# Audio tower on one core: the router's product at the weighted sums' tiling, its transposes a turn later, its scatters spread over three steps

## The chip, the cores and the metric

The kernel runs on one core of one Trainium2 chip. The metric is the device time of one launch in microseconds, the median of the runs. A profile is one execution of its own, recorded by the hardware; all durations below come from that one.

## The reference, cut to what matters

The input is 64 sequences of 375 frames of 128 values. Everything is float32.

```
# 1. mixer: 4 recurrent layers over the frames, then pooling of two frames into one token
z0 = tanh(|core[0]| * X * X)
for i in range(4):
    X = tanh(X @ W_in[i] + b_in[i])
    z[i+1] = tanh((|core[i+1]| * X * X) @ W_out[i] + b_out[i])
h = mean over z[0..4], then mean of each two frames     # 187 tokens of 128 per sequence
# 2. attention with 8 heads on n = layernorm(h)
scores = n Q[h] n^T ; w = softmax(scores) ; h = h + (w n) V[h]
# 3. feed forward on x = layernorm(h)
logits = x @ gate_w.T                                    # 8 experts
idx = top-1 of logits                                    # softmax over one value: weight 1
y = silu(x w1[idx]) * (x w3[idx]) @ w2[idx] + gelu(x sw1) @ sw2
h = h + y
```

## The kernel before

**Passes.** The 64 sequences are worked on as 32 pairs. A pass `it` runs from -2 to 33 and holds twelve steps, `n` = 0 to 11 (`STEPS`). Five stages of different pairs share a pass: pair `a` = it+2 is in the mixer, `b` = it+1 in pooling, first normalization and queries, `c` = it in scores and softmax, `d` = it-1 at the end of attention and in the second normalization, `e` = it-2 in the router. Passes 4 to 27 are a hardware loop of two passes a turn; the others are written out. After the passes come the rest of the shared expert (`shared_up`, `shared_down`; a few of its blocks stand inside passes 32 and 33) and the 101 tiles of the routed experts.

**Order.** Every engine runs its own instructions in the order in which the code issues them: `step(it, par)` of each engine is a list by step number, and semaphores join the engines. There is no scheduler: where a call stands in `step` is where it runs on that engine.

**TensorE (PE) in one pass:** 16 mixer products (`mixer`, 374 columns), 12 score blocks (`scores_of`, two products of 187 columns), 12 blocks of probability transposes (`main_T`, `tails_T`), 8 query products (`queries`), the values, and two groups of weighted sums (`weighted`). These put four heads side by side: each stationary tile is 32 columns wide, and head j writes partitions 32j to 32j+31 of the bank `pv_ps`.

**The router around it.** `heads_T` transposes the attention output into `d_ps`; VectorE (DVE) adds it to the residual (`merge`, L784 to L793) and takes the statistics; GpSimd (POOL) computes the reciprocal root (`ve2`, `rstd2`, L563, L565); DVE writes the second normalized rows at step 9 (L944, three instructions, one per 128 rows); PE transposes them at step 10 (L1071, `bank<-ident,rows`); DVE copies them to `xn2T` at step 11 (L955); PE multiplies them with the router's weights at step 0 of the next pass (L1281, the rows stationary, the 8 columns of `gate_sb` moving); DVE copies the logits (L906), picks the expert (`choose`, L828 to L840, step 2); PE counts the ranks (`rank`, step 4); DVE turns them into places (`place_rows`, L849 to L861, step 5); POOL scatters the three blocks of rows to memory (L536), one at step 7 and two at step 10.

**POOL** also squares the mixer's values (`square`, L532), squares the input (L559) and adds up the layers (`z_sum`, L580, at steps 5, 8, 9 and 11, two halves each). **ScalarE (ACT)** applies tanh and exp and evacuates part of the transposes.

All banks are named `bank`, `side_ps` or `score_ps` in the profile: `bank` is any of `pT0_ps`, `pT1_ps`, `pv_ps`, `d_ps`, and `wide` and `prob` hold queries and probabilities.

## Time and profile before

| | before |
|---|---|
| median of 3 runs | 1549.77 us (1549.43 to 1549.98) |
| the profiled execution | 1549.68 us |
| its span, first to last instruction | 1547.9 us |
| PE busy | 1519.9 us (98%) |
| DVE busy | 1015.9 us (66%) |
| ACT busy | 931.2 us (60%) |
| POOL busy | 867.4 us (56%) |
| granted TensorE clock | 0.998 of full |

The span is what the profile's rows cover; the time of a run lies a little above it. A row of a timeline gives the start in us from the span's start, the length in us, the engine, the line, the operation, what it writes and reads, and how many instructions were merged into it. The length of a PE row runs on over the start of the next one, since matmuls are pipelined: what a product takes from the engine is the distance from its start to the next start. The same holds for DVE, whose records overlap the next one by about a tenth of a microsecond.

### The profile page before, as it was taken

How to read it: one execution, taken by the hardware profiler on the slowest of the kernel's cores; microseconds unless marked ns; L12 is line 12 of the kernel's file. 1: busy time of each engine (PE TensorE's matmuls, PEld its weight loads, DVE VectorE, ACT ScalarE, POOL GpSimd, SP SyncE). 2: the span in 40 equal slices, each digit the busy share in tenths (PEclk: the TensorE clock that was granted, in tenths of full speed). 3: DMA queues.
4: the chain of work that ended last, by engine and by line, in shares of the span. 5: the costliest groups of instructions: out<-in, count | busy, mean ns of one | idle time of the engine just before them, and what ended most of it. 6: DMA issues, size and time to landing. Idle time of an engine off the chain costs nothing.

```text
span 1547.9 us, 39518 instructions
## 1 busy us (share of the span) xinstructions
PE 1519.9 (98%) x11309; PEld 1280.6 (83%) x11310; DVE 1015.9 (66%) x2935; ACT 931.2 (60%) x2131; POOL 867.4 (56%) x1079
## 2 busy tenths in 40 slices
PE   6999999999999999999999999999999999999997
PEld 2788888888888888888888888888787799999997
DVE  4567777677777777777677777678411147777775
ACT  4666666666666666666666666665433345555553
POOL 4555666665666665666665666662220026666665
PEclk9999999999999999999999999999999999999999
DMA  3001000011000011000011000001374423333332
GB/s 128 11 21 36 26 27 27 27 36 35 25 25 27 27 36 35 25 25 27 25 38 35 25 25 27 26 30 52 116 218 126 111 57 46 48 48 47 48 47 28
DMA packets 88128, 71.57 MB, mean 46 GB/s; under 512 B 10112, under 2 KB 79744, under 8 KB 87936
## 3 DMA queue, kind: packets, MB, share of 16 engines
q1 hardware_dynamic: 69616, 57.48, 12.9%
q0 software_dynamic: 17872, 13.01, 5.8%
q8 instruction: 35, 0.57, 0.2%
q10 hardware_dynamic: 576, 0.27, 0.1%
q14 instruction: 29, 0.24, 0.1%
HBM read 39.28 MB, written 32.10 MB: 46 GB/s over the span
## 4 chain that ended last, share of the span: by engine, by line
PE 96%; DVE 2%; ACT 1%; issue 0%; DMA 0%; POOL 0%; POOLq 0%; SPq 0%; ACTq 0%; DVEq 0%
PE side_ps L1066 16%; PE score_ps L1130 15%; PE side_ps L1098 7%; PE bank L1313 6%; PE score_ps L1313 6%; PE bank L1217 5%; PE bank L1150 5%; PE bank L1066 5%; PE side_ps L1099 3%; PE bank L1168 3%; PE bank L1325 3%; PE side_ps L1325 3%; PE score_ps L1201 3%; PE side_ps L1201 3%; PE bank L1172 3%; PE bank L1151 2%
## 5 line engine op out<-in xcount | busy, mean ns | idle before, releaser
L532 POOL TENSOR_TENSOR sq<-xl 128x374 f32<-128x374 f32 x240 | 194.4, 810 | 209.6 <-ACT xl L643 209.1
L1130 PE MATMUL score_ps<-xnT,wide 128*128 128x187 f32 x1512 | 305.2, 324 | 0.0
L902 DVE TENSOR_REDUCE neg_max<-score_ps 128x2 f32<-128x374 f32 x378 | 204.9, 542 | 133.0 <-PE score_ps L1130 123.9
L1130 PEld LDWEIGHTS score_ps<-xnT,wide 128*128 128x128 f32 x1512 | 244.3, 188 | 38.8 <-issue 0.6
L815 DVE COPY wide<-side_ps 128x374 f32<-128x374 f32 x253 | 138.2, 546 | 120.0 <-PE side_ps L1099 114.0
L643 ACT ACTIVATE xl<-side_ps,b_in_sb 128x374 f32<-128x374 f32 x248 | 142.0, 573 | 105.6 <-PE side_ps L1066 102.6
L580 POOL TENSOR_TENSOR z_sum<-z_sum,z 128x374 f32<-128x374 f32 x192 | 186.3, 994 | 12.9 <-ACT z L643 12.8
L678 ACT ACTIVATE wide<-score_ps,neg_max 128x187 f32<-128x187 f32 x378 | 136.5, 414 | 44.2 <-DVE neg_max L902 44.0
L615 POOL DMA_INDIRECT out_rows<-h_raw,tile_ids x76 | 118.9, 1564 | 78.4 <-DVE h_raw L1034 65.1
L1066 PE MATMUL side_ps<-xl,w_in_sb 128*128 128x374 f32 x372 | 155.0, 498 | 0.1
L1098 PE MATMUL side_ps<-xnT,q_sb 128*128 128x256 f32 x506 | 151.2, 380 | 0.6 <-ACT xnT L670 0.6
L678 ACT ACTIVATE prob<-score_ps,neg_max 128x187 f32<-128x187 f32 (+1 forms) x378 | 136.2, 414 | 22.4 <-DVE neg_max L902 22.3
L609 POOL CAST tile_ids<-z 128x1 int32<-128x1 f32 x101 | 77.1, 763 | 125.9 <-DMA z<-sorted_rows 101.2
L536 POOL DMA_INDIRECT sorted_rows<-rows,place_i x96 | 102.3, 1066 | 79.2 <-DVE place_i L861 44.7
L653 ACT ACTIVATE pT<-bank 128x374 f32<-128x374 f32 x128 | 62.2, 486 | 101.8 <-PE bank L1151 101.7
L1098 PEld LDWEIGHTS side_ps<-xnT,q_sb 128*128 128x128 f32 x506 | 89.0, 190 | 31.7 <-ACT xnT L670 0.8
L1066 PE MATMUL side_ps<-sq,w_out_c 128*128 128x374 f32 x256 | 105.7, 495 | 4.1 <-DVE sq L801 2.7
L1313 PE MATMUL bank<-xn,up_w 128*128 128x128 f32 x808 | 106.8, 275 | 0.0
L1099 PEld LDWEIGHTS side_ps<-xnT,q_sb 128*128 128x128 f32 x506 | 95.6, 189 | 13.5
L1313 PE MATMUL score_ps<-xn,up_w 128*128 128x128 f32 x808 | 106.7, 275 | 0.0
L643 ACT ACTIVATE z<-bank,b_out_sb 128x374 f32<-128x374 f32 x128 | 73.2, 572 | 55.4 <-PE bank L1066 55.2
L1066 PE MATMUL bank<-sq,w_out_c 128*128 128x374 f32 x256 | 102.2, 481 | 0.6 <-DVE sq L801 0.6
(179 smaller groups left out, 3392.6 us busy)
## 6 DMA issues: line engine op xcount, KB each, us to landing
xin<-in_xT SPq DMA_DIRECT2D x31, 374.0 KB, 3.1
z<-sorted_rows SPq DMA_DIRECT2D x101, 66.0 KB, 1.8
xn2T_store<-xn2T SPq DMA_DIRECT2D x32, 187.0 KB, 2.9
sq<-xn2T_store SPq DMA_DIRECT2D x31, 192.0 KB, 2.5
h_store<-rows SPq DMA_DIRECT2D x32, 128.0 KB
wide<-in_w SPq DMA_DIRECT2D x16, 256.0 KB, 3.8
w_sb<-in_w SPq DMA_DIRECT2D x1, 2048.0 KB, 9.4
h_store<-rows SPq DMA_DIRECT2D x32, 59.0 KB
```

The source lines that it names most:

```text
L532: gp.tensor_tensor(sq[i][:, h, :], xl[i][:, h, :], xl[i][:, h, :], ALU.mult).then_inc(s["squared"], 1)
L580: gp.tensor_tensor(z_sum[:, h, :], left[:, h, :], right[:, h, :], ALU.add)\
L615: gp.indirect_dma_start(out, bass.IndirectOffsetOnAxis(ap=tile_ids[n % RES][:, :], axis=0), res[n % RES][:, :], None, bounds_check=ROWS - ...
L643: act.activation(dst[:, h, :], mix_bank(a, u)[:, 0:FRAMES], ACT.Tanh, bias=bias[:, i:i + 1])\
L678: e = act.activation(prob[hp % 2][0:score_rows(n), row, half * HALF:half * HALF + TOK], scores_in(c, n)[:, t, :], ACT.Exp, bias=neg_max[0: ...
L815: dve.tensor_copy(qx[p][:, j // 2, :, HALF * (j % 2):HALF * (j % 2) + HALF], src).then_inc(s["qx_ok"], 1)
L902: dve.tensor_reduce(neg_max[0:score_rows(n), n % 4, :], scores_in(c, n), AX.X, ALU.max, negate=True)\
L1066: pe.matmul(mix_bank(a, u)[:, 0:FRAMES], w[:, i, :], rhs[:, h, :], start=True, stop=True)\
L1098: pe.matmul(out[:, :, main:main + 128], q_sb[:, j, :], mains_of(xnT[p][:, :]), start=True, stop=True)
L1099: pe.matmul(out[:, :, tail:tail + M1], q_sb[:, j, :], tails_of(xnT[p]).rearrange("p (b n) -> p b n", b=2), start=True, stop=True)\
L1130: v = pe.matmul(out[:, t, :], q, xnT[p][:, half * HALF:half * HALF + TOK], start=True, stop=True)
L1313: m = pe.matmul(up_ps[2 * i + n % 2][:, c * 128:c * 128 + 128], up_w[n % SLOTS][:, i, c * 128:c * 128 + 128], xgT[n % 2][:, :], start=True ...
```

## The change

The product of the router is turned round. `gate_pad` holds the 8 weight columns padded to 32 and is the stationary side; 128 rows of `xn2T` at a time are the moving side (`gate`). Its three products write partitions 0 to 95 of `pv_ps`, columns 374 to 501, behind the columns that the weighted sums use, and are issued at step 3 just before `weighted`. Since the logits then lie with the expert in the partition, DVE copies the 96 partitions to `lgT` (step 4) and PE transposes them back into `d_ps` (`logits_T`, step 5), where `choose` reads them (step 5). The mixer product with u = 7, which writes `pv_ps`, waits for that copy.

What comes before moves back: the merge of the second heads and the statistics from step 7 to 8, `ve2` and `rstd2` from step 8 to 10, the second normalization from step 9 to 11, the transposes of its rows from step 10 to step 0 of the next pass, their copy from DVE at step 11 to ACT at step 1 (for the last pair it stays on DVE). What follows moves back too: `rank` from step 4 to 6, `place_rows` from 5 to 7, `heads_T` of the second heads from 6 to 7. The query product of index 0 and the copy of `xnT` are issued earlier within step 6. The scatters stand at step 7, step 10 and step 2 of the next pass.

```diff
-                    if n == 8 and runs(d):
+                    if n == 10 and runs(d):
...
+                    if n == 2 and runs(f):
+                        scatter_rows(2, 1 - par)
...
-                        for t in range(1, RT):
-                            scatter_rows(t, par)
+                        scatter_rows(1, par)
...
+            def xnT_copy(b, par):
+
+                wait(act, s["xn_tr"], b + 1)
+                act.activation(xnT[1 - par][:, 0:COLS], b_ps[:, 0:COLS], ACT.Copy).then_inc(s["xnT_ok"], 1)
...
+                    if n == 6 and runs(b) and not alone(b):
+                        xnT_copy(b, par)
...
+                    if n == 1 and runs(e) and not last_pair(e):
+                        wait(act, s["xn2_tr"], e + 1)
+                        wait(act, s["xn2T_stored"], e * 16)
+                        act.activation(xn2T[:, :], d_ps[:, 0:PADDED], ACT.Copy).then_inc(s["xn2T_ok"], 1)
...
-                wait_apart(dve, s["logits_ok"], e + 1, s["gp_const"])
+                wait_apart(dve, s["lg_tr"], e + 1, s["gp_const"])
                 for t in range(RT):
-                    dve.max(top[:, t, :], logits[:, t, :]).then_inc(s["top_ok"], 1)
+                    dve.max(top[:, t, :], d_ps[:, 32 * t:32 * t + E]).then_inc(s["top_ok"], 1)
                 wait_apart(dve, s["top_ok"], e * RT + RT, s["gp_const"])
                 for t in range(RT):
-                    dve.max_index(top_i[:, t, :], top[:, t, :], logits[:, t, :]).then_inc(s["topi_ok"], 1)
+                    dve.max_index(top_i[:, t, :], top[:, t, :], d_ps[:, 32 * t:32 * t + E]).then_inc(s["topi_ok"], 1)
...
-                    if n == 1 and runs(e):
-                        wait(dve, s["gate_mm"], e + 1)
-                        dve.tensor_copy(logits[:, :, :], d_ps[:, 0:RT * E].rearrange("p (t e) -> p t e", t=RT))\
-                           .then_inc(s["logits_ok"], 1)
                     if n == 0 and runs(c):
                         qx_copy(c, 7, par)
+                    if n == 1 and last_pair(e):
+                        dve.wait_ge(s["xn2_tr"], PAIRS)
+                        dve.wait_ge(s["xn2T_stored"], (PAIRS - 1) * 16)
+                        dve.tensor_copy(xn2T[:, :], d_ps[:, 0:PADDED]).then_inc(s["xn2T_ok"], 1)
                     if n == 1 and runs(b):
                         pool(b, 0)
                         pool(b, 1)
                     if n == 1 and runs(c):
                         values_copy(c, par)
-                    if n == 2 and runs(e):
-                        choose(e)
                     if n == 3 and runs(b):
                         wait(dve, s["h_out"], b + 1)
                         layernorm([h_raw[:, t, :] for t in range(RT)], st1, mv1, "stat1", "mean1", b)
@@ -923,36 +935,40 @@
 
                         wait(dve, s["pv_mm"], d * 2 + 2)
                         weighted_copy(1)
+                    if n == 4 and runs(e):
+                        wait(dve, s["gate_mm"], e + 1)
+                        dve.tensor_copy(lgT[:, :], pv_ps[0:32 * RT, COLS:COLS + 128]).then_inc(s["lgT_ok"], 1)
                     if n == 4 and runs(b):
                         wait(dve, s["rstd1_ok"], b + 1)
                         for t in range(RT):
                             dve.tensor_scalar(xn[:, t, :], h_raw[:, t, :], mv1[:, t, 0:1], rstd1[:, t:t + 1],
                                               ALU.subtract, ALU.mult).then_inc(s["xn_ok"], 1)
                     if n == 5 and runs(e):
+                        choose(e)
+                    if n == 7 and runs(e):
                         place_rows(e, par)
                     if n >= 6 and runs(b):
                         qx_copy(b, n - 6 + (n > 9), 1 - par)
-                    if n == 7 and runs(d):
+                    if n == 8 and runs(d):
                         merge(d, 1, 1 - par)
-                    if n == 7 and runs(d):
+                    if n == 8 and runs(d):
                         wait(dve, s["h2_ok"], d * 2 + 2)
                         layernorm([h2[1 - par][:, t, :] for t in range(RT)], st2, mv2, "stat2", "mean2", d)
-                    if n == 9 and runs(d):
+                    if n == 9 and runs(b):
+                        qx_copy(b, 4, 1 - par)
+                    if n == 10 and runs(c):
+
+                        wait(dve, s["pv_mm"], c * 2 + 1)
+                        weighted_copy(0)
+                    if n == 11 and runs(d):
                         wait(dve, s["rstd2_ok"], d + 1)
                         wait(dve, scattered[1 - par], (d - 1 + par) * (RT * 8))
                         for t in range(RT):
                             dve.tensor_scalar(rows[1 - par][:, t, 0:D], h2[1 - par][:, t, :], mv2[:, t, 0:1],
                                               rstd2[:, t:t + 1], ALU.subtract, ALU.mult).then_inc(s["xn2_ok"], 1)
-                    if n == 9 and runs(b):
-                        qx_copy(b, 4, 1 - par)
-                    if n == 10 and runs(c):
-
-                        wait(dve, s["pv_mm"], c * 2 + 1)
-                        weighted_copy(0)
-                    if n == 11 and runs(d):
-                        wait(dve, s["xn2_tr"], d + 1)
-                        wait(dve, s["xn2T_stored"], d * 16)
-                        dve.tensor_copy(xn2T[:, :], d_ps[:, 0:PADDED]).then_inc(s["xn2T_ok"], 1)
+                    if isinstance(it, int) and (it, n) == (0, 11):
+                        dve.wait_ge(s["attn_weights"], 48)
+                        dve.tensor_copy(gate_pad[:, 0:E], gate_sb[:, :]).then_inc(s["gate_ready"], 1)
...
+                    if u == 7:
+                        wait(pe, s["lgT_ok"], a - 3)
...
+            def gate(e, a):
+
+                wait(pe, s["gate_ready"], 1)
+                wait(pe, s["xn2T_ok"], e + 1)
+                wait(pe, s["oT_ok"], e * 2 + 3 if not isinstance(e, int) or e + 1 < PAIRS else PAIRS * 2)
+                wait(pe, s["lgT_ok"], e)
+                if runs(a):
+                    wait(pe, s["mix_act"], a * 16 + 4)
+                else:
+                    pe.wait_ge(s["mix_act"], PAIRS * 16)
+                for t in range(RT):
+                    g = pe.matmul(pv_ps[32 * t:32 * t + 32, COLS:COLS + 128], gate_pad[:, :],
+                                  xn2T[:, t * 128:t * 128 + 128], start=True, stop=True)
+                g.then_inc(s["gate_mm"], 1)
+
+            def logits_T(e):
+
+                wait(pe, s["lgT_ok"], e + 1)
+                wait(pe, s["attn_ok"], e * 2 + 3 if not isinstance(e, int) or e + 1 < PAIRS else e * 2 + 2)
+                pe.transpose(d_ps[:, 0:32 * RT], lgT[:, :], ident[0:32 * RT, 0:32 * RT]).then_inc(s["lg_tr"], 1)
...
+                    if n == 0 and runs(e):
+                        wait(pe, s["xn2_ok"], e * RT + RT)
+                        three_transposes(lambda t: d_ps[:, t * 128:t * 128 + 128],
+                                         lambda t: rows[par][:, t, 0:D], s["xn2_tr"])
                     if n == 1 and runs(c):
                         values(c, par)
                     if n == 2 and runs(d):
                         if runs(e):
-                            wait(pe, s["logits_ok"], e + 1)
+                            wait(pe, s["xn2T_ok"], e + 1)
                         heads_T(d, 0)
                     if n == 2 and runs(b):
                         pooled_T(b)
-                    if n == 4 and runs(e):
-                        rank(e)
+                    if n == 3 and runs(e):
+                        gate(e, a)
                     if n == 3 and runs(d):
                         weighted(d, 1, 1 - par, a)
-                    if n == 6 and runs(d):
-                        wait(pe, s["next_ok"], d)
-                        heads_T(d, 1)
+                    if n == 5 and runs(e):
+                        logits_T(e)
                     if n == 7 and alone(b):
                         queries(b, 0, 1 - par)
                     if n >= 7 and runs(b):
                         queries(b, n - 6 + (n > 9), 1 - par)
                     if n == 9 and runs(c):
                         weighted(c, 0, par, a)
+                    if n == 6 and runs(b) and not alone(b):
+                        queries(b, 0, 1 - par)
                     if m < 2 and runs(a):
                         mixer(a, 4 * hp + 1 + m)
+                    if n == 6 and runs(e):
+                        rank(e)
+                    if n == 7 and runs(d):
+                        wait(pe, s["next_ok"], d)
+                        heads_T(d, 1)
                     if runs(b) and n == (6 if alone(b) else 5):
                         normed_T(b)
-                    if n == 6 and runs(b) and not alone(b):
-                        queries(b, 0, 1 - par)
                     if n == 9 and runs(b):
                         queries(b, 4, 1 - par)
                     if m == 2 and runs(c):
                         main_T(c, hp, 0)
                     if m == 1 and runs(q):
                         tails_T(q, two)
-                    if n == 10 and runs(d):
-                        wait(pe, s["xn2_ok"], d * RT + RT)
-                        three_transposes(lambda t: d_ps[:, t * 128:t * 128 + 128],
-                                         lambda t: rows[1 - par][:, t, 0:D], s["xn2_tr"])
-                    if n == 0 and runs(e):
-                        wait(pe, s["xn2T_ok"], e + 1)
-                        for t in range(RT):
-                            g = pe.matmul(d_ps[:, t * E:t * E + E], xn2T[:, t * 128:t * 128 + 128],
-                                          gate_sb[:, :], start=True, stop=True)
-                        g.then_inc(s["gate_mm"], 1)
```

On PE, step 0 and the begin of step 1 inside the loop, before:

```order
L1130 MATMUL score_ps<-xnT,wide 128x187 x2
L89 REGISTER_ALU
L1098 MATMUL side_ps<-xnT,q_sb 128x2x128
L1099 MATMUL side_ps<-xnT,q_sb 128x2x59
L89 REGISTER_ALU
L1066 MATMUL side_ps<-xin,w_in_sb 128x374
L89 REGISTER_ALU
L1281 MATMUL bank<-gate_sb,xn2T 128x8 x3
L1130 MATMUL score_ps<-xnT,wide 118x187 x2
```

and now:

```order
L1148 MATMUL score_ps<-xnT,wide 128x187 x2
L89 REGISTER_ALU
L1116 MATMUL side_ps<-xnT,q_sb 128x2x128
L1117 MATMUL side_ps<-xnT,q_sb 128x2x59
L89 ISA
L1089 MATMUL bank<-ident,rows 128x128 x3
L89 REGISTER_ALU
L1084 MATMUL side_ps<-xin,w_in_sb 128x374
L1148 MATMUL score_ps<-xnT,wide 118x187 x2
```

The transposes of the rows now stand between the query product and the second mixer product, and the router's product is gone from the place ahead of the scores.

On POOL, the end of a pass inside the loop (from the second addition of step 9 to the two of step 11), before, with the semaphores that each row waits for:

```order
L580 TENSOR_TENSOR z_sum<-z_sum,z 128x374 [waits z_added]
L536 DMA sorted_rows<-rows,place_i 97408x132 x2
L89 REGISTER_ALU
L89 REGISTER_ALU [waits mix_act]
L580 TENSOR_TENSOR z_sum<-z_sum,z 128x374 [waits z_added]
L89 REGISTER_ALU [waits mix_act]
L580 TENSOR_TENSOR z_sum<-z_sum,z 128x374 [waits z_added]
```

and now:

```order
L581 TENSOR_TENSOR z_sum<-z_sum,z 128x374 [waits z_added]
L96 ISA
L564 TENSOR_SCALAR ve<-mv 128x3 [waits mean2,filled]
L89 REGISTER_ALU
L566 TENSOR_TENSOR rstd<-ve,minus_half 128x3 [waits var2_eps]
L537 DMA sorted_rows<-rows,place_i 97408x132
L89 REGISTER_ALU
L89 REGISTER_ALU [waits mix_act]
L581 TENSOR_TENSOR z_sum<-z_sum,z 128x374 [waits z_added]
L89 REGISTER_ALU [waits mix_act]
L581 TENSOR_TENSOR z_sum<-z_sum,z 128x374 [waits z_added]
```

Where two scatters stood, there is now the reciprocal root and one scatter; the additions of step 11 follow in both.

On PE, steps 4 to 6 of pass 31, in which no mixer product is left, before:

```order
L1130 MATMUL score_ps<-xnT,wide 118x187 x2
L1150 MATMUL bank<-ident,wide 128x128 x2
L1151 MATMUL bank<-ident,wide 128x2x59
L1185 MATMUL bank<-chosen,before 128x32
L1188 MATMUL bank<-chosen,ones 128x24
L1188 MATMUL bank<-chosen,ones 128x16
L1188 MATMUL bank<-chosen,ones 128x8
L1150 MATMUL bank<-ident,wide 118x128 x2
L1151 MATMUL bank<-ident,wide 118x2x59
L1130 MATMUL score_ps<-xnT,wide 128x187 x2
L1150 MATMUL bank<-ident,prob 128x128 x2
L1151 MATMUL bank<-ident,prob 128x2x59
```

and now (`lgT` is the copy of the logits, `chosen` the result of `choose`):

```order
L1148 MATMUL score_ps<-xnT,wide 128x187 x2
L1191 MATMUL bank<-ident,lgT 128x96
L1168 MATMUL bank<-ident,prob 128x128 x2
L1169 MATMUL bank<-ident,prob 128x2x59
L1148 MATMUL side_ps<-xnT,wide 128x187 x2
L1223 MATMUL bank<-chosen,before 128x32
L1226 MATMUL bank<-chosen,ones 128x24
L1226 MATMUL bank<-chosen,ones 128x16
L1226 MATMUL bank<-chosen,ones 128x8
L1148 MATMUL side_ps<-xnT,wide 118x187 x2
L1168 MATMUL bank<-ident,prob 128x128 x2
```

Before, `rank` stood one step and more behind what `choose` reads; now one block of probability transposes and one score block stand between the transposed logits and `rank`. Inside the loop two mixer products, the transposes of `xn` and a query product stand there besides; in pass 33 nothing does.

## Rows read from the trace of the kernel before

**Rows 1.** The page's first part: busy us, share of the span and instructions of each engine

```profile
PE 1519.9 (98%) x11309; PEld 1280.6 (83%) x11310; DVE 1015.9 (66%) x2935; ACT 931.2 (60%) x2131; POOL 867.4 (56%) x1079
```

**Rows 2.** Busy us of each engine in stretches: loop, pass 31, shared expert

```profile
602.00:801.00 199.00, 199.00 (x1458) 162.47 (x1458) 145.84 (x457) 133.97 (x318) 128.81 (x163) 1.00 0.10 29
...
1064.00:1085.00 21.00, 19.30 (x184) 16.65 (x183) 17.83 (x62) 12.34 (x34) 4.75 (x7) 1.00 0.29 86
...
1112.00:1256.00 144.00, 144.00 (x899) 116.01 (x899) 24.23 (x66) 53.71 (x112) 12.00 (x12) 1.00 0.51 150
```

**Rows 3.** Timeline of PE in the loop, from step 10 to step 1

```profile
605.83 0.49 PE L1071 MATMUL bank<-ident,rows 128*128 128x128 f32 x3
606.16 0.80 PE L1130 MATMUL score_ps<-xnT,wide 128*128 128x187 f32 x4
...
608.07 0.38 PE L1150 MATMUL bank<-ident,prob 128*128 128x128 f32 x2
...
609.03 0.80 PE L1130 MATMUL score_ps<-xnT,wide 128*128 128x187 f32 x4
...
610.31 0.80 PE L1066 MATMUL side_ps<-xin,w_in_sb 128*128 128x374 f32 x2
610.95 0.73 PE L1281 MATMUL bank<-gate_sb,xn2T 128*128 128x8 f32 x6
611.53 0.87 PE L1130 MATMUL score_ps<-xnT,wide 128*118 128x187 f32 x4
612.25 0.38 PE L1150 MATMUL bank<-ident,prob 128*128 128x128 f32 x2
```

**Rows 4.** Timeline of PE in the loop, step 3

```profile
617.08 0.80 PE L1130 MATMUL score_ps<-xnT,wide 128*128 128x187 f32 x4
617.81 0.52 PE L1168 MATMUL bank<-pT,xv 128*32 128x187 f32 x8
618.15 0.50 PE L1172 MATMUL bank<-pT,xv_tail 118*32 118x187 f32 x8
```

**Rows 5.** Timeline of DVE in the loop, steps 9 and 11, single records at step 9

```profile
601.04 0.38 DVE L944 TENSOR_SCALAR rows<-rows,mv,rstd 128x128 f32<-128x128 f32 x1
601.35 0.84 DVE L944 TENSOR_SCALAR rows<-rows,mv,rstd 128x128 f32<-128x128 f32 x1
...
608.27 0.55 DVE L815 COPY wide<-side_ps 128x374 f32<-128x374 f32 x1 [0.73 <-PE side_ps L1099]
608.74 0.55 DVE L955 COPY xn2T<-bank 128x384 f32<-128x384 f32 x1
```

**Rows 6.** Timeline of POOL in the loop, steps 8 and 9

```profile
600.36 0.98 POOL L580 TENSOR_TENSOR z_sum<-z_sum,z 128x374 f32<-128x374 f32 x1
601.30 0.80 POOL L532 TENSOR_TENSOR sq<-xl 128x374 f32<-128x374 f32 x1
...
604.23 1.92 POOL L580 TENSOR_TENSOR z_sum<-z_sum,z 128x374 f32<-128x374 f32 x2
```

**Rows 7.** Timelines of POOL and DVE in pass 30

```profile
1058.05 0.23 POOL L563 TENSOR_SCALAR ve<-mv 128x3 f32<-128x3 f32 x1 [3.63 <-DVE mv L778]
1058.36 0.89 POOL L565 TENSOR_TENSOR rstd<-ve,minus_half 128x3 f32<-128x3 f32 x1
1059.45 1.09 POOL L536 DMA_INDIRECT sorted_rows<-rows,place_i  x1 [0.20 <-issue]
...
1060.11 0.85 DVE L944 TENSOR_SCALAR rows<-rows,mv,rstd 128x128 f32<-128x128 f32 x3
```

**Rows 8.** Timelines of POOL and DVE in the loop, at step 5

```profile
458.17 0.98 POOL L580 TENSOR_TENSOR z_sum<-z 128x374 f32<-128x374 f32 x1 [0.37 <-ACT z L643]
458.19 0.98 DVE L861 TENSOR_TENSOR place_i<-place_f,pad_far 128x3 int32<-128x3 f32 x1
```

**Rows 9.** Timeline of DVE in pass 33, first and last instruction of the choice

```profile
1111.45 0.30 DVE L828 MAX8 top<-logits 128x8 f32<-128x8 f32 x3
...
1112.76 0.18 DVE L840 TENSOR_TENSOR chosen<-is_top,valid 128x24 bf16<-128x24 f32 x1
```

31 lines of the change are left out of this document (16 added, 15 removed).

## The prediction

> **What bounds the kernel now.** I read the page's busy shares first, then the stretches, then the timelines of the engines side by side in one pass of the loop. The busy shares show PE at 98% and no other engine above 66% [rows 1]. The stretches say where this holds: in the loop PE is busy 199.00 of 199.00 us, and so it is in the shared expert behind the passes (144.00 of 144.00), while pass 31, in which the mixer has run out, has 19.30 of 21.00 on PE and 17.83 on DVE [rows 2]. So in the loop every tenth of a microsecond taken from PE shortens the run, and every new wait on PE lengthens it; nothing there is slack. The timeline of PE gives the prices as distances from start to start, and the timelines of DVE and POOL give the moment at which things are ready.
>
> **What the router's product gives back.** Its six records start at 610.95 and the next block at 611.53, so 0.58 us; that next block, four records of 187 columns, takes 0.72 (to 612.25) where it takes 0.64 elsewhere (609.03 to 610.31 is 1.28 for such a block of 4 x 187 columns and a query product of 2 x 374, the same number of columns) [rows 3]. Together 0.66 us per pass go.
>
> The new product is 3 x 128 columns in stationary tiles of 32 columns. The weighted sums show that form: eight records of 187 columns, two for each of four tiles, take 0.34 us the first time (617.81 to 618.15) [rows 4]. One tile's two records alone are 0.31 by their columns, since three transposes of 128 columns, one record each, take 0.33 (605.83 to 606.16), 0.11 each, which makes 0.16 for 187 columns [rows 3]. So the four tiles run beside each other, and three tiles with two records of 128 columns take 2 x 0.11 = 0.22. The bounds: 0 below, if the sums' own start hides it, and 6 x 0.11 = 0.66 above, if the tiles go one after another; I take 0.22, because the form is the neighbour's own. The change into the form costs once in any case: the block ahead of the sums takes 0.73 instead of 0.64 [rows 4], and the gate stands behind that change. The transposed logits are one record of 96 columns behind a stationary tile of 128: 0.10, the nearest row being the old product's 0.58 / 6, at most 0.11. Gain: 0.66 - 0.22 - 0.10 = 0.34 us a pass, between -0.11 and 0.56.
>
> The rest of the step costs PE nothing by itself: transposes, `rank` and `heads_T` are the same records elsewhere. DVE loses one copy of 0.47 (608.27 to 608.74 is such a distance) to ACT and gets one of 96 partitions; ACT and DVE are at 60 and 66%.
>
> **What is late next: the second normalization meets POOL's additions.** Now the DVE instructions of L944 are issued at step 11, right behind the query copy of that step, and PE wants their result at step 0. All times in this part count from the end of the query product of step 11, which before lay at 608.07 and now lies 0.33 earlier, at 607.74, since the transposes of the rows have left step 10 [rows 3].
>
> PE: a block of transposes and a mixer product (608.07 to 609.03, 0.96), a score block and a query product (609.03 to 610.31, 1.28): at +2.24 it wants the rows' transposes [rows 3].
>
> DVE: the query copy starts at +0.20 and ends its turn 0.47 later [rows 5], so the three instructions are due at +0.67, +0.93 and +1.19: undisturbed the three take 0.85 in all, 0.33 for the last [rows 7], which leaves 0.26 for each of the first two. Undisturbed they are done at +1.52, 0.7 us ahead of PE.
>
> POOL: the first addition of step 9 starts at 604.23, which is -3.51 in the new count and hangs on a tanh that does not move. An addition takes 0.94 (600.36 to 601.30) [rows 6], the small addition behind them 0.31 and the root with its pause 1.09 (1058.05, 1058.36, 1059.45), the scatter 1.09 [rows 7]: the additions of step 11 are due at -3.51 + 1.88 + 0.31 + 1.09 + 1.09 = +0.86. DVE's first instruction is over at about +0.93, its second is due then. POOL is ahead by 0.07 us.
>
> What that means a row shows: a three-element DVE instruction issued 0.02 us behind an addition on POOL lasted 0.98 us, until the addition was over [rows 8]; and of the normalization at step 9 the second instruction, due 0.05 us behind POOL's square, lasted 0.84 [rows 5, 6]. So the one that asks first goes, and the other waits for it; they take turns. The addition lets go after 0.73 (from 600.36 to 601.09, which is 601.04 plus the 0.05 by which 0.38 exceeds 0.33) to 0.84 (458.17 to 459.01, if three elements alone take 0.16 of the 0.98, my estimate). Granted at +0.93, the first addition holds the second instruction until +1.66 to +1.77; that ends its turn at +1.92 to +2.03. The second addition has been due since +1.87, goes first and holds the third until +2.65 to +2.87; with 0.33 for the last the rows are done at +2.98 to +3.20. PE waits from +2.24; with about 0.1 for loading the weights behind the wait (an estimate), 0.84 to 1.06, and I take 0.9. Behind PE's wait in its queue stand the mixer products and scores of steps 0 and 1, so all of PE stands still, and every other engine with it: the pass grows by 0.9.
>
> The Trainium skill ("SBUF — State Buffer", "Who interferes with whom") has the port pair that the two engines share as an exclusive lock, held for the whole instruction by whichever issues first. By that rule, the 0.98 us agrees, and this change is worse than its instruction count says, since it moves three such instructions from one meeting with POOL to another with PE waiting behind them.
>
> **The other waits** that the change makes come out covered in the loop: ACT copies `xn2T` under the mixer and score blocks of steps 1 and 2; between the transposed logits and `rank` stand six blocks, some 3.2 us (four of 0.64, two of 0.32), against 1.49 for the choice (1111.45 to 1112.94) [rows 9] and 0.25 around it; POOL's third scatter of 1.09 lies in its pause at step 2; the transfers are the same in number. Past the loop the cover is gone. From the transposed logits to `rank` 0.25 + 1.49 = 1.74 pass; in pass 30 0.33 + 0.32 + 0.64 of work lies between, in pass 31 0.96, in pass 32 a shared block covers it, in pass 33 nothing: waits of 0.45, 0.8 and 1.75. Pass 31 is bound by DVE as much as by PE [rows 2], so no gain is booked there: 3.0 of waits less 3 x 0.34 is +2.0 at the tail. With the delay in L944, pass 30 adds 0.9, and 0.64 because no first mixer product stands ahead of PE's wait: +3.5.
>
> **The sum.** 28 passes (2 to 29) have everything: 28 x (0.9 - 0.34) = +15.7, and +3.5: +19.2 us. From the profiled execution's own 1549.68 (span 1547.9; the median is 1549.77, 0.1 above) this gives 1568.9 us. Its own range is 1561 to 1575: 0.1 us more or less in the wait makes 2.8, the tail 2, the gate's 0.1 another 2.8.
>
> **The rivals.** (1) *The additions come behind the normalization*, the other side. It decides at 0.07 us between second instruction and addition for half of it, and at 0.33 us for all. For it: a pause of POOL before the root, which the pass 30 rows cannot show since there it waited; DVE a little earlier. Against: POOL has led by 0.02 and 0.05 in the two meetings seen and won both. All three undisturbed: 28 x -0.34 = -9.5 and +2.0: 1542.2 us. (2) *One instruction is blocked*: the second slips through, the third waits for one addition, granted at +1.19, until +1.92 to +2.03, done at +2.25 to +2.36: a wait of 0.1 to 0.2. 28 x (0.15 - 0.34) = -5.3, tail +2.0 and 0.8 for pass 30: 1547.2. (3) *The tiles do not run beside each other*, so the change does not do what it says: 0.44 more in 32 passes, +14: 1556 with (1), 1583 with the forecast. Against it, rows 4.
>
> One more rule of the same page ("A bandwidth-pool intuition that's wrong (but worth ruling out)") would lead to (1) or (2): descriptors of a GpSimd transfer wait for such a DVE instruction, which would hold the scatter and the additions behind it. The trace differs: in pass 30 the scatter that met all but its first 0.66 us with L944 took 1.09 and L944 0.85 [rows 7].
>
> **Chances.** Forecast 0.50; all undisturbed 0.22; one blocked 0.15; tiles in a row 0.06; another wait in the loop, the smaller slacks of step 6 or 9 used up, with a time above 1575, 0.07. About 0.2% (3.1 us) is what a measurement of this kernel tells from no change. Faster takes (1) and nearly half of (2): 0.29; the same the rest of (2) and a small part of the forecast's lower end: 0.11; slower 0.60. The range reaches from (1) to a little over the forecast: 1541 to 1578.
>
> **What would show it.** Right: PE waits at the transposes of the rows for L967's DVE instructions, about 0.9 us in each pass, two of the three instructions as long as 0.9 to 1.0; the router's product starts 0.22 us ahead of the sums; waits of PE at `rank` in passes 30, 31 and 33. The forecast is wrong if PE shows no wait in the loop (then the median lies near 1542), or if the gate's product takes much more than 0.22.

## The result, and the profile after

The changed kernel takes 1598.46 us (median of 4 runs, 1598.27 to 1600.03) where the kernel before, on the same chip, takes 1549.60 (4 runs, 1549.28 to 1549.98): a ratio of 1.0317, with a 95% interval of 1.0300 to 1.0335. That is 48.9 us more. The prediction had 19.2 us more (1568.9), and its range ended at 1578: the direction was right and the size was not.

The page of the changed kernel, the busy shares of section 1 and the lines of section 4, the chain that ended last:

```profile
PE 1518.3 (95%) x11341; PEld 1269.2 (79%) x11342; DVE 1067.7 (67%) x2906; ACT 933.8 (58%) x2162; POOL 872.5 (55%) x1079
...
PE side_ps L1084 15%; PE score_ps L1148 14%; PE side_ps L1116 6%; PE bank L1349 6%; PE score_ps L1349 6%; PE bank L1255 5%; PE bank L1084 5%; PE bank L1168 5%; DVE rows L967 4%; PE side_ps L1117 3%; PE bank L1211 3%; PE bank L1207 3%; PE side_ps L1361 3%; PE bank L1361 3%; PE score_ps L1239 3%
```

PE has gone from 98% [rows 1] to 95%, and one line of DVE that was nowhere in the chain holds 4% of it. The stretches say where: in the loop PE, which was never idle [rows 2], now is.

```profile
602.00:801.00 199.00, 190.52 (x1421) 153.77 (x1420) 148.79 (x438) 129.56 (x313) 122.69 (x154) 1.00 0.10 29
```

The columns are those of [rows 2]: the stretch, its length, and busy time with instructions of PE, PEld, DVE, ACT and POOL. 8.48 us of 199.00 are gone on PE, and the granted clock is full (1.00, the 2.4 GHz level), so it is not the clock. The view of waits of the changed kernel, for the whole run (what waited, for what, us in total, times, longest):

```profile
PE bank L1089 <- DVE rows L967: 47.5, 28, 1.8
...
PE bank L1223 <- DVE chosen L854: 3.6, 3, 1.6
...
PE bank L1089 <- DVE next_place L867: 1.3, 2, 0.7
```

28 waits of 1.70 us on average at the transposes of the rows, for the second normalization: the place that the prediction named, at twice its price. They stand in passes 3 to 30; the prediction had them in 2 to 30, one more. Inside 150 to 1000 us this is the only wait of PE. The other two lines belong to the tail, where the mixer has run out.

The timelines of the changed kernel in one pass, PE first, with the pass's two ends:

```profile
600.50 0.33 PE L1089 MATMUL bank<-ident,rows 128*128 128x128 f32 x1 [1.69 <-DVE rows L967]
...
607.71 0.31 PE L1183 MATMUL bank<-xn2T,gate_pad 128*32 128x128 f32 x3
607.75 0.35 PE L1207 MATMUL bank<-pT,xv 128*32 128x187 f32 x1
...
609.34 0.90 PE L1084 MATMUL side_ps<-xl,w_in_sb 128*128 128x374 f32 x2
...
613.30 0.25 PE L1191 MATMUL bank<-ident,lgT 96*128 96x96 f32 x1
...
633.22 0.38 PE L1117 MATMUL side_ps<-xnT,q_sb 128*128 128x118 f32 x2
635.29 0.44 PE L1089 MATMUL bank<-ident,rows 128*128 128x128 f32 x2 [1.70 <-DVE rows L967]
```

A pass is now 635.29 - 600.50 = 34.79 us long. It was 33.20: in the kernel before, the first instruction of the second normalization starts at 202.64 and, twelve passes on, at 601.04 [rows 5]. The gate and the weighted sums together take from 607.71 to 609.34, 1.63 us. In the kernel before the sums alone start at 617.81 [rows 4], and the next product follows at 619.22, so they take 1.41, and the gate adds 0.22:

```profile
619.22 0.90 PE L1066 MATMUL side_ps<-xl,w_in_sb 128*128 128x374 f32 x2
```

The transposed logits take 0.08: the next block starts at 613.38.

The other engines at the end of that pass:

```profile
630.75 0.57 ACT L646 ACTIVATE z<-bank,b_out_sb 128x374 f32<-128x374 f32 x1 [0.24 <-PE bank L1084]
631.09 1.09 POOL L537 DMA_INDIRECT sorted_rows<-rows,place_i  x1 [0.20 <-issue]
631.39 0.55 DVE L829 COPY wide<-side_ps 128x374 f32<-128x374 f32 x1 [0.73 <-PE side_ps L1117]
631.86 2.37 DVE L967 TENSOR_SCALAR rows<-rows,mv,rstd 128x128 f32<-128x128 f32 x1
632.21 1.91 POOL L581 TENSOR_TENSOR z_sum<-z_sum,z 128x374 f32<-128x374 f32 x2
634.08 0.81 POOL L533 TENSOR_TENSOR sq<-xl 128x374 f32<-128x374 f32 x1
634.14 0.84 DVE L967 TENSOR_SCALAR rows<-rows,mv,rstd 128x128 f32<-128x128 f32 x1
634.90 0.34 DVE L967 TENSOR_SCALAR rows<-rows,mv,rstd 128x128 f32<-128x128 f32 x1
```

This is what the prediction had otherwise. PE's query product of step 11 ends at 631.19, so its count makes the copy start at +0.20, the first normalization instruction +0.67, PE's wish +2.24 (633.43): all as it said. But the first instruction, which it let through in 0.26, lasts 2.37: it is issued while the scatter runs, 0.35 us before the first addition starts, and it ends about 0.1 us behind the end of the *second* addition. The second instruction then meets the square (0.84), the third is free.

### The profile page after: what moved, and what is told of

The parts are those of the page before. It is cut to its first block, busy times and chain, and to the rows that moved or that the text cites. A ratio compares the mean times of both kernels' runs of the same rounds, so it can differ in the third digit from the quotient of the medians.

```text
span 1598.2 us, 39688 instructions
## 1 busy us (share of the span) xinstructions
PE 1518.3 (95%) x11341; PEld 1269.2 (79%) x11342; DVE 1067.7 (67%) x2906; ACT 933.8 (58%) x2162; POOL 872.5 (55%) x1079
## 4 chain that ended last, share of the span: by engine, by line
PE 89%; DVE 6%; issue 3%; ACT 1%; DVEq 0%; POOL 0%; DMA 0%; POOLq 0%; SPq 0%; ACTq 0%
PE side_ps L1084 15%; PE score_ps L1148 14%; PE side_ps L1116 6%; PE bank L1349 6%; PE score_ps L1349 6%; PE bank L1255 5%; PE bank L1084 5%; PE bank L1168 5%; DVE rows L967 4%; PE side_ps L1117 3%; PE bank L1211 3%; PE bank L1207 3%; PE side_ps L1361 3%; PE bank L1361 3%; PE score_ps L1239 3%
## 5 line engine op out<-in xcount | busy, mean ns | idle before, releaser
L967 DVE TENSOR_SCALAR rows<-rows,mv,rstd 128x128 f32<-128x128 f32 x96 | 97.8, 1071 | 1.3 <-POOL rstd L566 1.3
L1349 PEld LDWEIGHTS bank<-xn,up_w 128*128 128x128 f32 x808 | 98.3, 192 | 0.2 <-issue 0.2
```

Of the source, the lines that this page charges most:

```text
L967: dve.tensor_scalar(rows[1 - par][:, t, 0:D], h2[1 - par][:, t, :], mv2[:, t, 0:1], rstd2[:, t:t + 1], ALU.subtract, ALU.mult).then_inc(s[ ...
L1349: m = pe.matmul(up_ps[2 * i + n % 2][:, c * 128:c * 128 + 128], up_w[n % SLOTS][:, i, c * 128:c * 128 + 128], xgT[n % 2][:, :], start=True ...
```

## The experiments

All times are medians in us; each ratio is against the kernel before, measured beside the run. The letters A, B and so on name rival explanations; each is put in words in the expectation in which it first stands. "First", "second" and "third" are the three instructions of the second normalization. The edits below are against the changed kernel unless another is named.

### Three ways to part the additions and the normalization, and an earlier normalization

`adds_later` takes the additions out of step 11 on POOL and issues them in step 0 of the next turn:

```diff
-                    if runs(a) and n in (5, 8, 9, 11):
+                    if runs(a) and n in (5, 8, 9):
...
+                    if n == 0 and runs(b):
+                        for h in range(2):
+                            wait(gp, s["mix_act"], b * 16 + 12 + h + 3)
+                            wait(gp, s["z_added"], b * 8 + 4 + h + 1)
+                            gp.tensor_tensor(z_sum[:, h, :], z_sum[:, h, :], z[4][:, h, :], ALU.add)\
+                              .then_inc(s["z_added"], 1)
```

> The changed kernel, with POOL's two additions of step 11 issued in step 0 of the next turn instead, between its two squares. Only the scatter still meets the normalization L967. Theory A (POOL keeps the shared port pair over instructions that follow each other without a pause; scatter and both additions each hold it): the first of the three DVE instructions lasts until the scatter ends, 1.2 to 1.4 us, the other two 0.33; rows done 0.3 us before PE wants them, no wait of PE in the loop: 1598.5 - 28 x 1.95 = 1544 us. Theory B (the scatter alone holds the pair, for longer than its record shows, and the additions do not matter): the first still lasts 2.3, PE waits 1.1 to 1.4 a pass: 1580 to 1585 us. Theory C (a scatter holds nothing, only additions do): the same 1544 us as A, but all three instructions last 0.33.

Measured: 1547.86 (ratio 0.9981, 0.9971 to 0.9991), and no wait of PE from 150 to 1000 us. POOL and DVE of `adds_later` in a pass of the loop, and in the last pass that has the additions:

```profile
604.11 1.09 POOL L537 DMA_INDIRECT sorted_rows<-rows,place_i  x1 [0.20 <-issue]
604.87 0.35 DVE L973 TENSOR_SCALAR rows<-rows,mv,rstd 128x128 f32<-128x128 f32 x1
...
1031.52 1.09 POOL L537 DMA_INDIRECT sorted_rows<-rows,place_i  x1 [0.20 <-issue]
1032.29 2.35 DVE L973 TENSOR_SCALAR rows<-rows,mv,rstd 128x128 f32<-128x128 f32 x1
1032.64 1.91 POOL L551 TENSOR_TENSOR z_sum<-z_sum,z 128x374 f32<-128x374 f32 x2
```

In the loop the first is issued at the same moment of the scatter as in the changed kernel (0.76 behind its start) and takes 0.35: the scatter by itself holds nothing, which is against theories A and B in this point. Past the loop no square stands between, the additions follow the scatter again, and the first lasts 2.35. Same instruction, same scatter: the additions make the difference, although the first would have been over when they start.

`adds_wait` leaves the additions in step 11 and lets them wait:

```diff
+                        if k == 3 and runs(d):
+                            wait_apart(gp, s["xn2_ok"], d * RT + RT, s["filled"])
```

> The changed kernel, with one wait more on POOL: the additions of step 11 wait until all three instructions of the normalization L967 are done. Theory A: first instruction 1.2 to 1.4 us (scatter only), others 0.33, no wait of PE in the loop, 1544 us, unless the additions, squares and pooled sums that come some 1 us later on POOL make PE wait elsewhere (at most 1 us a pass, 1572). Theory B: first 2.3 us, all later: 1580 to 1600 us. Theory C: 0.33 each, 1544 us.

Measured: 1545.70 (0.9972, 0.9961 to 0.9984); three free instructions, no wait of PE for them, and no wait elsewhere from the later additions.

`scatter_behind` issues the scatter behind the additions (`if n == 10 and runs(e): scatter_rows(1, par)` becomes `n == 11`, written below the additions).

> The changed kernel, with the scatter of step 10 issued behind the two additions of step 11. POOL's additions then start about where the scatter started, 0.7 us before the first normalization instruction is issued, if their tanh is there. Theory A: the first instruction is held to the end of the second addition (1.3 us, done at +1.9 to +2.0 by the count of the prediction), the second or third by the scatter behind it (about 1.1), done at +3.2 to +3.5: PE waits 1.0 to 1.4 a pass, 1572 to 1583 us. Theory B: the first instruction is free (0.33), the scatter comes too late to hold more than the third: 1544 to 1560 us. Theory C: the first is held 1.3 us, the others free: PE waits 0.3 to 0.5, 1552 to 1558 us.

Measured: 1547.80 (0.9987, 0.9977 to 0.9996). DVE and POOL of this kernel:

```profile
603.01 1.91 POOL L581 TENSOR_TENSOR z_sum<-z_sum,z 128x374 f32<-128x374 f32 x2
603.98 1.02 DVE L967 TENSOR_SCALAR rows<-rows,mv,rstd 128x128 f32<-128x128 f32 x1
604.93 0.33 DVE L967 TENSOR_SCALAR rows<-rows,mv,rstd 128x128 f32<-128x128 f32 x1
605.10 1.13 POOL L537 DMA_INDIRECT sorted_rows<-rows,place_i  x1 [0.18 <-issue]
```

The additions start 1.3 us earlier against the normalization (0.97 ahead of the first instead of 0.35 behind it), right behind the root, the first meets only the second addition (1.02) and the other two are free, the scatter beside them notwithstanding. Theories A and C had a longer hold and a wait of PE, and PE waits not at all; B had the first free, which it is not, though the time lies in B's range.

`norm_step9` moves POOL's root (`ve2`, `rstd2`) to step 9 between the two squares and the normalization to step 9 on DVE, between the two query copies; the transposes stay in step 0:

```diff
-                    if n == 10 and runs(d):
+                    if n == 9 and runs(d):
                         wait_apart(gp, s["mean2"], d * RT + RT, s["filled"])
...
-                    if n == 11 and runs(d):
+                    if n == 9 and runs(d):
                         wait(dve, s["rstd2_ok"], d + 1)
```

> The changed kernel, with POOL's root in step 9 between its two squares and the normalization L967 in step 9 between the two query copies, where DVE stands idle 1.0 us; the transposes of the rows stay in step 0. The meeting with scatter and additions of steps 10 and 11 is gone. By all theories PE does not wait for the rows in the loop, and what is left is the prediction's gain of 0.34 to 0.36 us a pass and its tail of +2.0 to +3: 1541 to 1545 us. A time near 1598 would mean that the stall does not come from the meeting at all; 1550 or above, that the gate in its new form gives nothing back.

Measured: 1546.27 (0.9968, 0.9957 to 0.9980). Two rows of PE of this kernel, the same line in two passes that follow each other:

```profile
600.53 0.60 PE L1116 MATMUL side_ps<-xnT,q_sb 128*128 128x256 f32 x2
...
633.41 0.60 PE L1116 MATMUL side_ps<-xnT,q_sb 128*128 128x256 f32 x2
```

A pass is 32.88. So without the stall the change gives back 33.20 - 32.88 = 0.32 us a pass, and the stall costs 34.79 - 32.88 = 1.91. It also beats both kernels, by 4 us against the one before, as do `adds_wait` and two later runs.

### What holds the first instruction so long

Two facts had to be joined: an addition that starts only after the instruction would be over holds it, and a second addition holds it too. Three small displacements, and the gate's price beside them.

`adds_shift` puts `gp.tensor_copy(idle_p[:, :], minus_half[:, :])`, a copy of 128x3 into a tile of its own, ahead of the two additions; `adds_gap` puts it between them; `norm_shift` puts `dve.memset(idle_d[:, :], 0.0)` ahead of the normalization.

> The changed kernel, with one small POOL copy (128x3) ahead of the two additions of step 11, which moves them back by about 0.2 us: the first addition then starts 0.55 to 0.6 us behind the first normalization instruction instead of 0.35. Theory M (a normalization instruction that is in its last stretch when the first of two additions starts is held until the second is over): the first two instructions are free (0.34), the third, under way from +0.51 to +0.85, lasts 2.1; rows ready 0.7 to 0.8 us earlier than in the changed kernel, PE waits about 1.1 a pass: 1574 to 1577 us. Theory N (an instruction is held by one POOL instruction only, and gets the ports when that is over): the third lasts 1.1, done at +1.7: PE waits 0.1 to 0.2: 1547 to 1551 us. Theory P (the first is always held to the end of the additions when it is issued while the scatter runs, however far they are): first still 2.4 or more, 1598 to 1605 us.

Measured: 1604.77 (1.0349, 1.0332 to 1.0366).

> The changed kernel, with the small POOL copy between the two additions of step 11 instead of ahead of them. Theory M, if the hold goes with the second addition following the first without a pause: the first instruction now gets the ports at the end of the first addition (1.4 us), the second is held by the second addition (1.2), the third by the square or free: rows done 0 to 0.4 us earlier, 1587 to 1600 us. If the hold does not care for the pause: the first lasts 2.6, rows done 0.2 later, 1603 to 1606 us. Theory N says 1.4 for the first as well.

Measured: 1605.30 (1.0353, 1.0335 to 1.0370).

> The changed kernel, with one small DVE memset (128x3) ahead of the three normalization instructions, which issues them 0.06 to 0.1 us later: the first addition then starts 0.25 to 0.3 us behind the first of them instead of 0.35. Theory M: first instruction 2.3 (held to the end of the second addition), second 0.84 by the square, 1598 us again. Theory N (the 2.36 is a coincidence at 0.35): first 1.3 to 1.4 (held by the first addition), second about 1.0 by the second addition, third 0.8 by the square: rows done at the same moment, 1595 to 1599 us; the times agree, the three durations tell them apart.

Measured: 1598.75 (1.0311, 1.0294 to 1.0328). The first instruction in `adds_shift`, with POOL beside it:

```profile
632.79 1.09 POOL L538 DMA_INDIRECT sorted_rows<-rows,place_i  x1 [0.20 <-issue]
633.56 2.48 DVE L970 TENSOR_SCALAR rows<-rows,mv,rstd 128x128 f32<-128x128 f32 x1
633.89 0.20 POOL L572 COPY idle_p<-minus_half 128x3 f32<-128x3 f32 x1
634.05 1.90 POOL L584 TENSOR_TENSOR z_sum<-z_sum,z 128x374 f32<-128x374 f32 x2
```

and in `adds_gap`:

```profile
634.06 2.49 DVE L970 TENSOR_SCALAR rows<-rows,mv,rstd 128x128 f32<-128x128 f32 x1
634.42 0.99 POOL L582 TENSOR_TENSOR z_sum<-z_sum,z 128x374 f32<-128x374 f32 x1
635.34 0.19 POOL L585 COPY idle_p<-minus_half 128x3 f32<-128x3 f32 x1
635.49 0.96 POOL L582 TENSOR_TENSOR z_sum<-z_sum,z 128x374 f32<-128x374 f32 x1
```

Three POOL instructions in a row, whichever the order, hold it 2.48 and 2.49: it stands behind all of them. Theories M and N, which went by when an addition starts, fall in `adds_shift`; P, by which whatever is issued while the scatter runs is held to the end of the additions, stands in both. `norm_shift` told nothing: the memset ran beside the end of the copy, the first was issued 0.01 us later and lasted 2.35.

`gate_twice` is `norm_step9` with the gate's three products issued twice:

> The kernel norm_step9 (normalization in step 9), with the gate's three products issued twice in every pass. If the three tiles of 32 columns run beside each other, as the prediction has it, one more set costs 0.16 to 0.22 us a pass: 32 x 0.2 = +6.4 over norm_step9's 1546.3, so 1551 to 1554 us. If they run one after another: 0.66 a pass, +21, 1567 us. If they vanish in the start of the weighted sums: +0.

Measured: 1553.20 (1.0019, 1.0010 to 1.0029), 6.9 us over `norm_step9`, 0.22 in each of 32 passes, where one tile after another would have cost 0.66. The tiles run beside each other, so the third rival falls.

`adds_chain` makes the second addition wait for the first, which it did not need to. `adds_wait_one` makes the additions wait for the first of the three instructions.

```diff
 adds_chain
-                                wait(gp, s["z_added"], a * 8 + 2 * (k - 1) + h + 1)
+                                wait(gp, s["z_added"], a * 8 + 2 * (k - 1) + h + 1 + (k == 3 and h))
 adds_wait_one
+                        if k == 3 and runs(d):
+                            wait_apart(gp, s["xn2_ok"], d * RT + 1, s["filled"])
```

> The changed kernel, where the second addition of step 11 waits for the first to be over (it needs nothing of it; in the changed kernel both are ready when the scatter ends). Theory Q (a normalization instruction stands behind every POOL instruction that was handed to the engine before it, and not behind those that were not yet): the first gets in at the end of the first addition, 1.4 us, and the rest follow it or are held once: rows done 0.5 to 1.4 us earlier, 1545 to 1584 us. Theory K (what decides is that the two additions are the same operation without a pause of more than a tenth between them): the first lasts 2.4 again, 1598 to 1601 us.

Measured: 1594.69 (1.0283, 1.0266 to 1.0300). DVE and POOL of `adds_chain`:

```profile
629.29 1.43 DVE L967 TENSOR_SCALAR rows<-rows,mv,rstd 128x128 f32<-128x128 f32 x1
629.64 0.99 POOL L581 TENSOR_TENSOR z_sum<-z_sum,z 128x374 f32<-128x374 f32 x1
630.65 1.12 DVE L967 TENSOR_SCALAR rows<-rows,mv,rstd 128x128 f32<-128x128 f32 x1
630.71 0.97 POOL L581 TENSOR_TENSOR z_sum<-z_sum,z 128x374 f32<-128x374 f32 x1
```

The first now gets in between the additions, 0.1 behind the end of the first: 1.43 instead of 2.37, as theory Q said and K did not. The second and the third are then held by the second addition and the square (1.12, 0.84), so that only 0.13 us a pass comes of it; the time lies outside the range that Q had given.

> The changed kernel, where the additions of step 11 wait for the first of the three normalization instructions (in adds_wait they wait for all three). The first addition then starts about 0.45 us behind the first instruction, when the second is under way (from +0.25) and just before the third is issued (+0.51). Theory Q: the third stands behind both additions: done at +2.35 to +2.45, PE waits 0.8 to 0.9 a pass, 1567 to 1571 us; if the second is caught as well, the third follows 0.3 later and the time is near 1578. Theory N (held by one POOL instruction at most, turns): third done at +1.5, no wait of PE, 1545 to 1547 us.

Measured: 1546.99 (0.9977, 0.9966 to 0.9989). In the loop the wait let the additions start later than reckoned (0.66 instead of 0.45 behind the first), and all three were free; the time therefore tells nothing. The passes outside the loop have the meeting. One of them in `adds_wait_one`:

```profile
178.03 0.98 POOL L583 TENSOR_TENSOR z_sum<-z_sum,z 128x374 f32<-128x374 f32 x1
178.09 1.01 DVE L969 TENSOR_SCALAR rows<-rows,mv,rstd 128x128 f32<-128x128 f32 x1
```

That is the third instruction, issued 0.06 behind the start of the first addition. It is held by that one alone and gets in ahead of the second, which follows without a pause. An instruction issued *before* the first addition stands behind both, and one issued just *after* it behind one. I had expected both here.

### The order of handing over

`norm_first` issues the three instructions ahead of the query copy of step 11 (the block moves up above `qx_copy` in the DVE step), some 0.8 us earlier.

> The changed kernel, with the three normalization instructions of step 11 ahead of that step's query copy on DVE, where DVE stands idle for 0.7 us. They are issued as soon as the root is there, some 0.8 us earlier: all within the first half of the scatter, while the two additions behind it have not been handed to POOL yet (the last register work of POOL's sequencer lies 0.36 us behind the scatter's start). Theory Q (only what POOL was handed before counts): all three free, 0.34 to 0.4, PE does not wait for them; the query copy comes 0.4 to 0.5 later, under cover: 1544 to 1548 us. Theory P (whatever is issued while the scatter runs, with additions behind it, is held until these are over): the first lasts 3 us or more, and the query copy behind it is late as well: 1590 us or more.

Measured: 1613.40 (1.0416, 1.0394 to 1.0438), worse than the changed kernel. Of its waits of PE from 150 to 1000 us there is one line, and its DVE and POOL follow:

```profile
PE side_ps L1116 <- DVE wide L829: 43.8, 24, 1.8
```

```profile
634.03 1.15 POOL L537 DMA_INDIRECT sorted_rows<-rows,place_i  x1 [0.20 <-issue]
634.13 0.34 DVE L954 TENSOR_SCALAR rows<-rows,mv,rstd 128x128 f32<-128x128 f32 x1
634.38 2.83 DVE L954 TENSOR_SCALAR rows<-rows,mv,rstd 128x128 f32<-128x128 f32 x1
635.21 1.91 POOL L581 TENSOR_TENSOR z_sum<-z_sum,z 128x374 f32<-128x374 f32 x2
```

The third is issued 0.35 us behind the scatter's start and 0.83 us ahead of the first addition, more than twice its own length, and still stands behind both. The second, issued 0.10 behind the scatter's start, is free. The query copy behind the third comes only when that is over (637.13), and PE waits 1.8 for the copy instead. Theory P falls: the second, issued while the scatter runs, is free. Theory Q had the moment from which it counts wrong: between 0.10 and 0.35 us behind the scatter's start, not later.

So I formed theory R, and `norm_first_wait` is `norm_first` with the wait of `adds_wait`:

> The kernel norm_first, where POOL's additions of step 11 also wait until the three normalization instructions are done. Theory R (formed from norm_first: a two-port instruction of DVE stands behind every addition that POOL has been handed before it, even while POOL is still busy with the scatter in front of them; the scatter itself holds nothing): the third instruction, issued 0.35 us behind the scatter's start as before, is now free, 0.34, the query copy follows it, no wait of PE in the loop, 1544 to 1549 us. Rival S (the scatter takes the ports a third of a microsecond after its start and holds what comes then until it ends, additions or not): the third lasts 1.1 to 1.3, the query copy comes 0.9 later, PE waits 0 to 0.2 a pass, 1546 to 1553 us. Rival T (a normalization ahead of the query copy is late by itself, whatever the additions do): 1590 us or more.

Measured: 1545.99 (0.9969, 0.9957 to 0.9980), and no wait of PE from 150 to 1000 us. POOL and DVE of this kernel, second and third instruction in one row:

```profile
605.36 1.15 POOL L537 DMA_INDIRECT sorted_rows<-rows,place_i  x1 [0.20 <-issue]
605.46 0.60 DVE L956 TENSOR_SCALAR rows<-rows,mv,rstd 128x128 f32<-128x128 f32 x2
606.54 0.99 POOL L583 TENSOR_TENSOR z_sum<-z_sum,z 128x374 f32<-128x374 f32 x1
```

The addition starts 0.03 us behind the end of the scatter, as it did in `norm_first` (635.21 - 635.18). Nothing that POOL's records show has moved: the same scatter, the same start of the additions. Only the moment from which the additions could be handed to POOL lies behind the third instruction now, and the third is free where it was held 2.83. R is what I take for a meeting behind a scatter; S and T are out. What sets the moment is not shown: the tanh that the first addition waits for was over in `norm_first` at 632.66, 1.37 before the scatter started, and the second instruction, issued at 634.13, was free all the same. The tanh of the second addition was over at 634.26, between the free instruction and the held one.

## Why the prediction missed

**The router's product: right.** Predicted a gain of 0.34 a pass, measured 0.32 (33.20 to 32.88). The gate was to take 0.22 and takes it (1.63 for gate and sums, where the sums alone took 1.41); a second set of products costs 0.22 a pass. The transposed logits were put at 0.10 and take 0.08. One sign of it came otherwise: the sums were to start 0.22 behind the gate, and their first record starts 0.04 behind (607.75), presumably that of the fourth tile, which the gate leaves free; those of the other tiles follow 0.24 behind the gate's start.

**Where PE is late: right.** The wait is at the transposes of the rows for L967, in 28 passes, and no other wait came up in the loop. The moments of PE and DVE also hold, to a few hundredths: +0.20, +0.67, +2.24 for the copy, the first instruction and PE's wish; the additions were due at +0.86 and start at +1.02. The sign that two of the three instructions would last 0.9 to 1.0 did not come: they last 2.37, 0.84 and 0.34.

**The failing step: "they take turns".** The prediction let the first instruction through, because it was due 0.19 before an addition, and had the second held by one addition and the third by the other: rows done at +2.98 to +3.20, a wait of 0.9. It judged by the moments at which records start. What the runs show is that one instruction stands behind both additions. The tanh that the first addition waits for is over at 629.72 on ACT and that of the second at 631.32, 0.23 behind the scatter's start, so both are ready while the scatter in front of them still runs, and a normalization instruction that comes at 631.86 waits for both together; that they have then been handed to POOL is my inference. That makes 2.37 for the first, 0.84 for the second behind the square, which comes next on POOL and which the prediction did not count, and 0.34: done at 635.24, +4.05, and PE goes on at 635.29 (the prediction had put 0.1 there for the weights, an estimate; it is 0.05). The stall is 1.91 a pass instead of 0.9. The extra 1.0 x 28 = 28 us is nearly all of the 29.6 us between forecast and result.

Rows that speak against turns stood in the trace of the kernel before. In [rows 5] the normalization's first instruction, issued 0.68 us behind the start of an addition, takes 0.38 and goes ahead of the square; in one of the first passes of the same kernel it is issued 0.82 behind the start, still 0.16 before the addition ends, and waits for the square as well:

```profile
135.42 0.98 POOL L580 TENSOR_TENSOR z_sum<-z_sum,z 128x374 f32<-128x374 f32 x1
...
136.24 1.02 DVE L944 TENSOR_SCALAR rows<-rows,mv,rstd 128x128 f32<-128x128 f32 x1
```

I read only the pass in the middle, where the two engines seemed to alternate. But these rows don't show either that whatever is ready goes first. The tanh that the square of [rows 6] waits for is over at 600.21, before the addition in front of the square even starts, and the normalization instruction of 601.04 still goes ahead of that square:

```profile
599.64 0.57 ACT L643 ACTIVATE xl<-side_ps,b_in_sb 128x374 f32<-128x374 f32 x1
```

Both passes would also fit ports that pass on 0.73 to 0.84 us into the addition, the prediction's own figure: at 0.68 DVE is in time, at 0.82 it is not. What that can't give is an instruction that waits through two additions, and this happens in these runs only behind a scatter.

**The rule of the page.** In the rows, the one that waits is not the one whose record starts later: in `norm_first` an instruction issued 0.83 us ahead of an addition waits for it. The Trainium skill ("SBUF — State Buffer", "Who interferes with whom") gives the pair of ports to whoever issues first, for the whole instruction. With "issues" read as "has been handed to its engine" the runs can be made to agree, though no run here shows the moment of handing over, and no turn is due to anyone; the prediction cited the rule and then read it by starts. The same page of the Trainium skill, in the section "A bandwidth-pool intuition that's wrong (but worth ruling out)", has a GpSimd transfer wait for its descriptors while a DVE copy holds the shared port. Here a scatter beside one or two of them takes 1.09 (`adds_later`), beside three 1.15 (`norm_first_wait`), and 1.09 in [rows 7]: 0.06 us at most, so for instructions of 0.34 the prediction's dismissal of it was right.

**The tail: right in kind, low in size.** Predicted +2.0 without the stall in pass 30. From the last transposes of the pooled rows to the end of the span the kernel before takes 1547.9 - 1044.94 = 502.96, the changed one 1598.2 - 1090.52 = 507.68: +4.7. The same rows in the kernel before:

```profile
1044.94 0.41 PE L1071 MATMUL side_ps<-ident,pooled 128*128 128x128 f32 x2
```

and in the changed kernel:

```profile
1090.52 0.38 PE L1089 MATMUL side_ps<-ident,pooled 128*128 128x128 f32 x2
```

The waits at `rank` were predicted at 3.0 and are 3.6. Not predicted at all: `heads_T` of the second half, now right behind `rank`, waits for `next_place` twice (1.3), and ACT's copy of `xn2T` is late once (0.6). `adds_wait`, which has no stall, has the same +4.7 (1542.5 - 1034.84 = 507.66), so the tail is a cost of the moved steps and not of the meeting.

**The sum.** 28 x (1.91 - 0.32) = 44.5 and the tail's 4.7 make 49.2, against 50.3 between the spans and 48.9 between the medians. **The rivals:** "the additions come behind the normalization" did not happen by itself, but `adds_wait` forces it and lands at 1545.70 where the rival had 1542.2; its tail was the part too low. The second rival let one instruction be blocked, and two were. That one instruction could be held by more than one POOL instruction was no rival, and the range, which took its upper end from the forecast's own turns, could not hold it.

**What stays open.** That the additions behind a scatter cause the long hold is shown, by `norm_first` and `norm_first_wait`. The rule of handing over is inferred: no record here shows the moment at which POOL takes an instruction that it has yet to start. If there is such a moment, it lies between 0.10 and 0.35 us behind the scatter's start in `norm_first`, and between 0.68 and 0.82 behind an addition's start for the square in the kernel before, where the square had been ready for 0.83 and more; why it is so late there no run tells. Every normalization instruction in these traces that is held by more than one POOL instruction was issued beside a scatter, so whether POOL instructions without one can hold in a piece is not shown. Whether the ports or another thing that the engines share keep this order the runs don't tell. The tail was not repaired in any run.

## What to carry to other kernels

When a short instruction of DVE meets POOL at shared ports, don't reckon with turns, and don't go by what starts before yours. List what POOL has ready behind its present instruction: behind a scatter two additions went first in one piece, and the price was the sum. Take that sum as the upper bound, since being ready isn't yet being ahead: twice here a DVE instruction got through before one that was ready. Look at the same meeting in more than one pass, in the first and last ones too, since those with another offset show which rule is at work. The cure is cheap: a semaphore wait that releases POOL's next batch only behind the short instruction (1598.5 to 1545.7 us here), or another step for the short instruction; moving it earlier without that made it worse (1613.4).

## What the runs showed of the hardware

- A DVE normalization instruction of 0.34 us lasts 2.37 us when it is issued beside a scatter on POOL with two additions ready behind it, 2.48 or 2.49 with a small copy among them, and 2.83 when it is issued earlier in the scatter, although the first of the additions starts 0.35 to 0.83 us later; it ends 0.1 us behind the end of the last.
- The scatter by itself holds no such instruction: 0.35 beside it. Nor do the instructions hold it noticeably: 1.09 to 1.15.
- With the additions held back by a semaphore, and starting at the same moment, the same instruction is free (`norm_first_wait`). One wait between the two additions makes 1.43 of 2.37.
- Being ready does not by itself put a POOL instruction ahead: a square whose input was there at 600.21 let a DVE instruction of 601.04 through.
- The gate's three tiles of 32 stationary and 128 moving columns add 0.22 us to the weighted sums (1.41 to 1.63), and a second set adds 0.22 a pass.
